# Projections of q, k and v on two 64-row tiles of TensorE, and key tiles in groups of two

**Trace summary.** How to read it: one execution, slowest core, us unless ns; L and a number is a source line. 1 busy time by engine, 2 the same in 40 slices (tenths; PEclk the granted TensorE clock), 3 DMA queues, 4 the chain that set the end, 5 groups by cost and what they waited for, 6 DMA issues and landing times.

```text
span 2931.9 us, 57373 instructions
## 1 busy us (share of the span) xinstructions
PE 2833.7 (97%) x15872; PEld 1639.2 (56%) x15872; DVE 2132.2 (73%) x3444; ACT 1766.3 (60%) x3142; POOL 1088.0 (37%) x1534
## 2 busy tenths in 40 slices
PE   7999999999999999999999999999999999999966
PEld 5444455555555555555555555555555555555555
DVE  5565567777777777777777777777777777677767
ACT  3666666666666666666666666666666666666631
POOL 1222233343343343343343343343343343344334
PEclk9999999999999999999999999999999999999987
DMA  5223242332332332332332332332332332222211
GB/s 153 84 78 84 77 110 72 98 96 71 98 96 71 96 97 71 96 97 71 96 98 71 96 90 78 95 98 71 86 106 71 94 98 77 74 77 81 65 56 41
DMA packets 273512, 251.76 MB, mean 86 GB/s; under 512 B 35248, under 2 KB 223792, under 8 KB 273200
## 3 DMA queue, kind: packets, MB, share of 16 engines
q1 hardware_dynamic: 197680, 209.14, 25.5%
q10 hardware_dynamic: 75776, 41.95, 4.8%
HBM read 108.41 MB, written 75.50 MB: 63 GB/s over the span
## 4 chain that ended last, share of the span: by engine, by line
PE 49%; DVE 27%; issue 16%; ACT 3%; POOL 1%; ACTq 1%; DVEq 1%; DMA 1%; SPq 0%; POOLq 0%
PE side L925 18%; PE context L976 17%; PE score L966 13%; DVE neg_max L741 10%; DVE mix L775 4%; ACT e_ring L576 3%; DVE stats L704 3%; DVE mix L780 2%; DVE gate L796 1%; DVE c_hi L695 1%; DVE x L765 1%; POOL v_scaled L441 1%; DVE att L757 1%; PE context L925 1%; DVE att L710 1%
## 5 line engine op out<-in xcount | busy, mean ns | idle before, releaser
L576 ACT ACTIVATE e_ring<-score,neg_max 128x1024 f32<-128x1024 f32 x1024 | 1133.8, 1112 | 769.8 <-DVE neg_max L741 766.7
L741 DVE TENSOR_REDUCE neg_max<-score 128x1 f32<-128x1024 f32 x1024 | 1203.8, 1217 | 267.3 <-PE score L966 267.3
L976 PE MATMUL context<-e_ring,v_scaled 128*64 128x512 f32 x4096 | 992.1, 605 | 24.4 <-POOL v_scaled L441 21.8
L441 POOL TENSOR_TENSOR v_scaled<-v_pair,e_inv 128x128 f32<-128x128 f32 x512 | 207.9, 406 | 1178.2 <-DVE e_inv L746 1145.3
L976 PEld LDWEIGHTS context<-e_ring,v_scaled 128*64 128x64 f32 x4096 | 248.5, 136 | 510.1 <-issue 428.3
L966 PE MATMUL score<-q_hi,k_hi 64*128 64x512 f32 x1024 | 457.6, 447 | 5.6 <-ACT e_ring L576 3.3
L966 PE MATMUL score<-q_hi,kx_hi 64*128 64x512 f32 x1024 | 457.8, 447 | 1.9
L966 PE MATMUL score<-q_lo,k_hi 64*128 64x512 f32 x1024 | 400.4, 391 | 0.0
L966 PE MATMUL score<-q_lo,kx_hi 64*128 64x512 f32 x1024 | 400.3, 391 | 0.0
L966 PE MATMUL score<-q_hi,k_lo 64*128 64x512 f32 x1024 | 399.5, 390 | 0.0
L966 PE MATMUL score<-q_hi,kx_lo 64*128 64x512 f32 x1024 | 399.4, 390 | 0.0
(11 more groups left out here) (158 smaller groups left out, 4864.9 us busy)
## 6 DMA issues: line engine op xcount, KB each, us to landing
kx_hi<-k_hi SPq DMA_DIRECT2D x256, 128.0 KB, 2.3
kx_lo<-k_lo SPq DMA_DIRECT2D x256, 128.0 KB, 2.4
v_pair<-v_scr SPq DMA_DIRECT2D x64, 512.0 KB, 4.0
c_scr<-c_out ACTq DMA_DIRECT2D x64, 512.0 KB, 3.2
c_in<-c_scr SPq DMA_DIRECT2D x64, 512.0 KB, 3.6
v_scr<-v_out SPq DMA_DIRECT2D x60, 512.0 KB, 3.2
w_raw<-in_wqk SPq DMA_DIRECT2D x128, 128.0 KB, 2.6
x_n<-in_x SPq DMA_DIRECT2D x64, 128.0 KB, 2.7
```

The costliest lines, as they stand in the source:

```text
L441: pool.tensor_tensor(v_scaled[:, kt % 2, :].rearrange("p (h c) -> p h c", h=2), v_pair[:, s.par, kt, :].rearrange("p (h c) -> p h c", h=2) ...
L576: act.activation(e_ring[:, (2 * kt + h) % 4, :], score[h][:, :], ACT.Exp, bias=neg_max[:, kt % 2, h:h + 1], accum_out=e_sum[:, kt % 2, h:h ...
L741: dve.reduce_max(neg_max[:, kt % 2, h:h + 1], score[h][:, :], AX.X, negate=True).then_inc(max_done, 1)
L976: mm = pe.matmul(context[head_rows(h), halves(c)], v_scaled[:, kt % 2, head_rows(h)], e_ring[:, (2 * kt + h) % 4, halves(c)], start=kt == ...
```

**Timings so far.**

| what | value |
|---|---|
| median of 3 runs | 2931.98 us (2930.16 to 2933.48) |
| profiled execution | 2933.67 us, span 2931.9 us |
| granted TensorE clock | 0.987 |
| TensorE busy | 2833.7 us, 97% of the span, 15872 matmuls |
| VectorE busy | 2132.2 us, 73% |
| ScalarE busy | 1766.3 us, 60% |
| GpSimd busy | 1088.0 us, 37% |
| context matmuls: idle before them | 24.4 us, of it 21.8 us for GpSimd's v_scaled |

**Task.**

```python
x = x + layernorm(attention(layernorm(x)))      # x: (8, 1024, 256)
x = x + layernorm(ffn(layernorm(x)))

# attention: q, k, v = x @ w.T + b per head (16 heads of 64)
scores = einsum('bhqp,bhkp->bhqk', q, k) / sqrt(64)
attn = softmax(scores, axis=2)                   # over the queries q
ctx = einsum('bhqk,bhkp->bqhp', attn, v);  out = concat(ctx) @ l_w.T + l_b

# ffn: xr, xk mix each token with the one before it
out = sigmoid(xr @ W_r.T) * (relu(xk @ W_k.T) ** 2 @ W_v.T)
```

**Modification.**

- Each 512-column unit of the q, k and v projections becomes 12 matmuls of 64 rows in place of 6 of 128 rows, and two units run side by side on the two halves of the array. For this x is kept by token halves (each half of the partitions holds all features of one half of the tokens), and the weights lie on both halves; DMAs swap the halves.
- TensorE's order in a slot is four groups of: scores, context of two key tiles, scores, side work. The side work of the first three groups is projections; full-height work (feed-forward, transposes, output projection) is in the last group. Scores run two key tiles ahead; the ring of exponentials has eight entries in place of four.
- k is kept once per half in place of twice, the context is loaded into the tile of its low part, the feed-forward part runs one slot later, and the lists of the other engines are reordered to match. The program is unrolled further.

```diff
-            def project_v(i, c):
-                take(1 - c, (in_step, in_at(i, ("v0", "v1")[c])))
-                pe.wait_ge(in_step, in_at(i, "low"))
-                split_product(side[1 - c][:, :],
-                              [(xn_hi[:, k, :], xn_lo[:, k, :], wv_hi[:, k, halves(c)], wv_lo[:, k, halves(c)])
-                               for k in range(DC)]).then_inc(v_done, 1)
...
+            def unit_qk(u, buf):
                 kind, half = QK[u]
-                w = W_Q[half] if kind == "q" else W_K
...
+                w, rows = W_Q[half] if kind == "q" else W_K, head_rows(half)
+                return AT_QK[u], qk_done, [
+                    t for k in range(DC) for other in range(2)
+                    for t in split_terms(w_hi[rows, k, other, w], w_lo[rows, k, other, w],
+                                         xt_hi[rows, buf, k, other, :], xt_lo[rows, buf, k, other, :])]
...
+            def project_pair(on_low_rows, on_high_rows):
+                for k in range(6 * DC):
+                    for bank, done, terms in (on_low_rows, on_high_rows):
+                        a, b = terms[k]
+                        mm = pe.matmul(bank, a, b, start=k == 0, stop=k == 6 * DC - 1)
...
 # TensorE, one slot (waits cut)
-                for kt in range(KT):
-                    scores(s.i, s.par, kt + 1)
-                    weighted(s.i, kt)
-                    # kt 0: project_qk 3, transpose_xn; 1: project_v 0, transpose_y; 2: project_v 1
-                    # kt 2 to 4: project_qk(s.i + 1, kt - 2); 3: feed_k; 4: feed_r; 5: feed_v; 5 to 7: project_out
+                for g, side_work in enumerate((first_side, second_side, third_side, fourth_side)):
+                    scores_ahead(s, 2 * g + 2)
+                    weighted(s.i, 2 * g)
+                    weighted(s.i, 2 * g + 1)
+                    scores_ahead(s, 2 * g + 3)
+                    side_work(s)
+                    # first:  project_pair(unit_qk(0), unit_qk(1))
+                    # second: project_pair(unit_qk(2), own_v(1));  third: project_pair(own_v(0), unit_qk(3))
+                    # fourth: feed_k, feed_r, transpose_y, project_out, transpose_xn, feed_v
...
+            def swap_rows(dst, src, done):
+                for r in range(2):
+                    sp.dma_start(dst[head_rows(r)].bitcast(F32), src[head_rows(1 - r)].bitcast(F32)).then_inc(done, 16)
+            def move_w(n):
+                sp.wait_ge(w_lo_done, n + 2)
...
+                for part in (w_hi, w_lo):
+                    swap_rows(part[:, :, 1, :], part[:, :, 0, :], w_other_dma)
+            def move_xn(j, r, buf, t):
+                sp.wait_ge(xn_step, xn_at(j, "low"))
...
+                for part in (xn_hi, xn_lo):
+                    swap_rows(part[:, :, 1, :], part[:, :, 0, :], xn_other_dma)
```

More of the change, by code:

```diff
@@ L201, in v_at, with __init__ @@
         def v_at(i, c):
-            return i * 2 + (c + 3)
+            return i * 2 + (V_ORDER.index(c) + 3)
         class Slot:
-            def __init__(self, i, b, p, par, qk=True, pre=True, post=True, tail=True, more=True):
-                self.i, self.b, self.p, self.par, self.more = i, b, p, par, more
-                self.qk, self.pre, self.post, self.tail = qk, pre, post, tail
-        def walk(fori, first_tiles, slot, last_slot):
-            first_tiles()
[L214 to L225, removed]
+            def __init__(self, i, b, p, par, odd, last=False, high_rows=False, depth=4, pre=True, xt=True, w=True,
+                         qk=True, more=True):
+                self.i, self.b, self.p, self.par, self.r = i, b, p, par, int(high_rows)
+                self.xt_now, self.xt_later = odd ^ last, 1 - odd
+                self.b_next = b + 1 if last else b
+                self.opening = depth == 0 and not last
+                self.pre, self.xt, self.w, self.qk, self.more = pre, xt, w, qk, more
+                self.out, self.post, self.ffn, self.fin = (depth >= d for d in (1, 2, 3, 4))
@@ new lines, in walk, with batch @@
+        def walk(fori, first_tiles, slot, last_slot):
+            def batch(b, odd, depth=4, xt_last=True):
+                with fori(0, 2) as q:
+                    for par in range(2):
+                        slot(Slot(b * 8 + q * 2 + par, b, q * 2 + par, par, odd, depth=depth))
+                for p in range(4, KT):
+                    slot(Slot(b * 8 + p, b, p, p % 2, odd, last=p == 7, high_rows=True, depth=depth,
+                              xt=p < 7 or xt_last))
+            first_tiles()
+            batch(0, 0, depth=0)
+            for p in range(KT):
+                slot(Slot(8 + p, 1, p, p % 2, 1, last=p == 7, high_rows=p >= 4, depth=min(p + 1, 4)))
+            with fori(1, B // 2 - 1) as pair_of_batches:
+                for odd in range(2):
+                    batch(pair_of_batches * 2 + odd, odd)
+            batch(B - 2, 0, xt_last=False)
@@ L228, in walk @@
                 for par in range(2):
[L229 to L234, removed]
+                    slot(Slot(q * 2 + (first + par), B - 1, q * 2 + par, par, 1, pre=False, xt=False))
+            slot(Slot(first + 6, B - 1, 6, 0, 1, pre=False, xt=False, w=False))
+            slot(Slot(first + 7, B - 1, 7, 1, 1, pre=False, xt=False, w=False, qk=False, more=False))
+            last_slot(first, first - 1, first - 2, first - 3, 0, opening=True)
             with fori(0, 3) as q:
                 for par in range(2):
[L237 to L240, removed]
+                    last_slot(*(q * 2 + (first + 1 + par - d) for d in range(4)), 1 - par)
+            last_slot(first + 7, first + 6, first + 5, first + 4, 1)
+            last_slot(None, first + 7, first + 6, first + 5, 0)
+            last_slot(None, None, first + 7, first + 6, 1)
+            last_slot(None, None, None, first + 7, 0)
         def halves(c):
@@ L260, in first_bank, with first_v_out @@
             return (context, score[1])[t % 2][:, halves(c)]
+        def first_v_out(t):
+            return (c_out[:, :], e_ring[:, 4, :])[t % 2]
         def first_transposed(t):
-            bank = side[t - 6][:, :] if t >= 6 else (score[0], score[1], context)[t // 2][:, halves(t % 2)]
+            bank = side[t - 6][:, :] if t >= 6 else (context, score[1], score[0])[t // 2][:, halves(t % 2)]
             return bank[:, 0:D]
-        SIDE0, SIDE1, LAST_K, LAST_R, LAST_Y = range(5)
-        banks = [side[0][:, :], side[1][:, :], context[:, 0:HALF], context[:, HALF:S], score[0][:, 0:HALF]]
+        AT_K, AT_R, AT_Y = context[:, 0:D], context[:, HALF:HALF + D], context[:, HALF + D:S]
@@ L271, in context_parts @@
+        AT_OUT, AT_XN, AT_V = side[0][:, 0:D], side[1][:, 0:D], side[1][:, D:2 * D]
+        AT_V0, AT_V1 = side[0][:, :], side[1][:, :]
+        AT_QK = (side[1][:, :], side[0][:, :], side[0][:, :], side[1][:, :])
+        LAST_OUT, LAST_Y = (score[0][:, 0:D], AT_OUT), score[1][:, 0:D]
         def context_parts(odd):
             if odd:
-                return [t[:, B % 2, 0, :].rearrange("p (g c) -> p g c", c=P) for t in (xt_hi, xt_lo)]
+                return [t[:, B % 2, 0, :, :].rearrange("p s (g c) -> p (s g) c", c=P) for t in (xt_hi, xt_lo)]
@@ L288, in _ @@
                              x_tiles[4 * g:4 * g + 4].rearrange("n p d -> p n d")).then_inc(first_x_dma[g], 16)
-            sp.dma_start(e_ring[:, 0:2, :], wv).then_inc(wv_dma, 16)
+            for r in range(2):
+                for other in range(2):
+                    sp.dma_start(raw_wv[head_rows(r), :, other, :],
+                                 wv[head_rows(r ^ other), :, halves(r)]).then_inc(wv_dma, 16)
             sp.dma_start(v_bias[:, :], vb.partition_broadcast(P)).then_inc(bias_dma, 16)
@@ new lines, in slot, with last_slot @@
+                if s.pre:
+                    for c in V_ORDER:
+                        store_v(s.i, s.b + 1, s.p, c)
+                if s.qk:
+                    move_k(s.i + 1, 1 - s.par, 1)
+                if s.more:
+                    if s.pre:
+                        sp.wait_ge(v_out_dma, s.i * 32 + 48)
+                        sp.sem_inc(sp_passed, 1)
+                    load_v(s.i + 1, 1 - s.par)
+            def last_slot(n, a, o, f, par, opening=False):
+                if n is not None:
+                    if not opening:
+                        sp.wait_ge(c_hi_done, n)
+                        sp.sem_inc(sp_passed, 1)
+                    load_context(n, 16 * SLOTS + 16, n + 1 if opening else n, par)
+                if a is not None:
+                    sp.wait_ge(post_step, post_at(a - 1, "x1"))
@@ L474, in first_tiles @@
                 split_w(0)
-                for u in range(3):
+                power_in(0)
+                for u in range(4):
                     split_qk(0, 0, u)
+                for kt in range(2):
+                    scale_v(0, 0, kt)
+                split_w(1)
             def power_in(i):
@@ L515, in last_slot @@
-            def last_slot(n, a, o, par, more=True):
```

(256 more changed lines are left out.)

586 lines of the change are left out of this document (268 added, 318 removed).

**After the run.** Slower: a run takes 1.2% more time than it did.

The changed kernel takes 2965.22 us (median of 4 runs, 2962.6 to 2971.09), against 2931.24 us: 1.2% slower, ratio 1.0118 with a 95% interval of 1.01 to 1.0135. The profiled execution took 2971.09 us, its span is 2969.0 us, the granted clock 0.959 in place of 0.987.

What follows compares the result with a forecast made beforehand. The prediction took TensorE to bound the kernel, the gain being fewer switches between kinds of work. It summed 2932 - 110 - 20 + 15 + 30 = 2847 us and predicted 2845 us, range 2785 to 2905.

Steps and rivals of the forecast that it cites:

- switches: TensorE's changes between kinds of work: 24 a slot before, 10 after; fourteen fewer over 64 slots save about 110 us.
- scaled v: TensorE's waits for context weights, 22 us in all, mostly go because these are scaled two key tiles ahead: 20 us saved.
- score banks: Banks turn round faster between score blocks; maximum and exponential fit with under 1 us to spare: 30 us charged.
- start and end: Swaps by DMA lengthen the start, the feed-forward part one slot later the end: some 15 us lost.
- TensorE bounds the kernel: In the steady slots TensorE hardly waits, and its page row is 97% busy.
- 64-row pairs win nothing by themselves: In the projections, twelve 64-row pairs replace twelve full matmuls, so splitting alone gains nothing.
- everything with 512 columns goes at this pace: On TensorE, once running, all 512-column work goes at one pace; a 128-row projection matmul follows its predecessor by 0.24 us.
- The price of a switch: Late starts on TensorE cost 0.37 us per round of score, context and side work, about 0.12 us a switch.
- That rival: VectorE's side work lands before the maxima; three projection windows a slot miss by 0.8 us: 150 us, about 2965; slower 0.11.

**Why the prediction missed: the gain was there, two in-order lists gave it away.**

The change makes the kernel 1.2% slower, 2965.2 us against 2931.2 us, because transfers and splits that TensorE waits for stand behind others in the in-order lists of SyncE and GpSimd. With three orders turned round and nothing else (the load of v ahead of k's transfers, the transfers of x first in the last slot of a sequence, the context's split first in the rounds behind the last slot), the same change took 2834.3 us: 131 us, four times the 34 us by which it was slower. The forecast was 2845 us, between 2785 and 2905, with 0.85 for faster.

By stages of the profiled executions the forecast was -100 us for all slots (switches -110, scaled v -20, score banks +30) and +15 us for start and end. The 50 other slots gave -98 us, but start and end cost +79, the seven last slots of a sequence +41 and the six further slots of the first sequence +15: these three are the miss.

- That TensorE bounds the kernel, and that 64-row pairs win nothing by themselves: right in the steady slots. A pair still follows the one before by 0.23 us. That everything with 512 columns goes at this pace: not the context, whose pairs follow each other by 0.43 us at the full clock.
- Fourteen fewer switches save 110 us: the source of the gain was right, the size was low, and the match with the 115 us by which TensorE was busy less was in part luck, as its matmuls ran longer at the low clock. With the three orders it is busy for 152 us less.
- The price of a switch, put at 0.12 us (0.37 us a round of scores, context and side work): too small for the context. Eight pairs of context in a row take 3.59 us, two times four took 2 x 1.87, so each block of context costs 0.15 us that had been read as work. An estimate with it: before, a slot pays eight rounds of 0.52 us; after, four of 0.34 us and some 0.3 us around the full-height work. That is 2.5 us a slot instead of 1.7, and with the 0.4 us a slot of waits for scaled v that went too it fits the free-running slots, which fell from 44.0 to 41.0 us. The Trainium skill says that changing the tiling mode drains TensorE (TensorEngine Tiling (Array Packing), Key Properties); the trace agrees, with 0.08 to 0.10 us more at the step across each change and 0.05 to 0.10 us more at the pair behind it, while the step from 64-row scores to 64-row projections takes 0.23 us like any other.
- Waits for scaled v vanish, 20 us: wrong as the kernel stood, 18.2 us were left. The load of v was the last thing in SyncE's list, behind four transfers of k at 0.5 to 0.6 us each. Only with the load put ahead of them did the wait fall to 0.2 us; that alone took the kernel to 2909.0 us, 56 us less. The split and the swap of the next weights stood behind the scaling, and TensorE's waits for the swapped weights fell with it, from 24.1 to 8.2 us.
- Start and end, 15 us in all: this is the step of the sum that failed most. They cost 79 us (start 15.8, end 62.9). The forecast counted one more stage and some transfers, and did not follow the closing rounds, the rounds of work behind the last slot, in which GpSimd came to the context's split 6.5 us after its input was there. With the split put first the end shrank by 43 us and the kernel took 2925.4 us. The start's 16 us were not tried; TensorE's waits there sum to 36 us against 19 before, and 12.5 us of them are one wait for the swapped tiles of x.
- Waits at the score banks, 30 us, and as the way to be slower 150 us of them: they are 20 us, against 3 us before. That rival named 2965 us, the measured time, but by luck: its mechanism did not occur.
- Not in the forecast at all: the last slot of a sequence projects the next sequence's x, whose last tile is swapped in that very slot. These transfers stood behind the loads of tokens, context and weights in SyncE's list, and seven slots took 47 to 51 us against 41 to 43 of most others. With the x of the own sequence (part of the result from other data, equal work) these slots took 41 to 42 us and the kernel 2916.4 us; with only the x transfers issued first, the kernel took 2933.3 us.
- The clock, also not in the forecast, made the long waits dearer. After a wait of 5.7 us pairs went at 0.43 us in place of 0.23 and the granted clock was 0.50, the lower of the two levels, 1.2 GHz; over that whole slot it is 0.93, without the long waits 1.00. In the seven long slots 38 of 53 us are waiting, and the other 15 go with the low clock. The Trainium skill describes waits for DMA that put TensorE back to half its clock (TensorE: Matmul & The Clock Gate, "HAM oscillation — how this bites in real kernels"); the trace agrees, with these figures.

What stays open: 20 us at the end and 16 us at the start against the kernel before, and the six further slots of the first sequence, which even with v loaded early take what they took before (230.9 us in both) although TensorE has less to do in them. Its waits there are then 9.6 us for score banks and 4.4 us for the swapped weights; no run took them away. And the three orders were not tried in the kernel before, in which TensorE is idle for 98 us in all.

**What to carry to other kernels.**

When a change makes the bounding engine faster and adds transfers or splits in front of it, walk each in-order list once, entry by entry: for every operand of the bounding engine, when is its input ready, what stands ahead of it, and what stands behind it. Do it separately for the steady loop, for its seams (here the change of sequence) and for the closing rounds, as the steady slot alone showed a gain here. And count an entry of a DMA queue at its issue cost: with some 0.6 us for each half-height transfer, four of them ahead of a load held it back by 3.1 us a slot, and what stood behind that load made it 56 us.

**What the runs showed of the hardware.**

The swaps by halves (64 to 160 KB) and the weight loads (64 and 128 KB) mostly cost SyncE's queue 0.60 to 0.66 us each to issue, the loads of v or of the context (512 KB) 0.34 to 0.37 us, and the load of a token tile (128 KB, as a transfer of k) 0.37 us: the bytes do not set it. A pair of the 64-column context matmuls takes 0.43 us at the full clock, where a pair of 64-row matmuls takes 0.23 us, and a block of them costs 0.15 us besides the 0.10 us by which the first pair of scores behind it is late. With the x transfers issued first, a wait of 2.14 us was followed within 2 us by the granted clock of 0.50 and 0.43 us a pair, while another slot with a wait of 3.05 us kept 1.00: a short wait can cost the clock, and its length alone did not decide it here.
